# Mixing of values: where ScalarE copies a group's last turned block

### What does this kernel compute?

```python
out = jnp.einsum('bhcd,bhdn->bhcn', attn, v)          # 8 heads, 96 x 96 weights, v in 4 x 4 blocks
out = _from_blocks(out, b, HEADS, c, h1, w1, N)
out = lax.conv_general_dilated(out, proj_w, (1, 1), 'VALID', dimension_numbers=DN)   # 48 -> 48 channels
...
x = x + _L0_conv_ref(_gn(x), ...)                     # x: (2, 48, 512, 512), float32
```

### Which lines change?

`turned_out` of a group's last block leaves the end of `group` and is called in the first step of the next group, behind that step's two take copies. After the last group it is called once by itself.

```diff
@@ group(j, s, first=False, early=False), on ScalarE
                     for i in range(NB):
                         ...
                         act.wait_ge(att_done, n + 1)
                         take(0, i % 2)
                         take(1, i % 2).then_inc(taken, 1)
                         if i:
                             ...
                             turned_out(n - 1, s, i - 1)
-                    turned_out(NB * j + NB - 1, s, NB - 1)
+                        elif not first:
+                            turned_out(n - 1, 1 - s, NB - 1)
 
                 act.wait_ge(mixed_clear, 1)
                 group(0, 0, first=True, early=True)
                 ...
                     group(2 * i, 0)
                     group(2 * i + 1, 1)
+                turned_out(NB * GROUPS - 1, 1, NB - 1)
```

### What did one profiled run look like?

How to read it: one execution, slowest core, us unless ns; L and a number is a source line. 1 busy time by engine, 2 the same in 40 slices (tenths; PEclk the granted TensorE clock), 3 DMA queues, 4 the chain that set the end, 5 groups by cost and what they waited for, 6 DMA issues and landing times. The chain is left out here.

```text
span 10308.6 us, 212168 instructions
## 1 busy us (share of the span) xinstructions
PE 9246.9 (90%) x72264; PEld 8907.2 (86%) x72264; DVE 7667.8 (74%) x15533; ACT 6274.5 (61%) x11047; POOL 2990.7 (29%) x4335
## 2 busy tenths in 40 slices
PE   3999999999999998999799999999999999999100
PEld 3999999999999997777599999999999999999100
DVE  8888888777777775555577777777899987777323
ACT  3777777777777774444366668999633346666000
POOL 0000000000000000000166666666666666666000
PEclk9999999999999998999999999999999999999555
DMA  8888887666666675999888896777766657777899
GB/s 268 168 171 167 169 168 144 131 130 131 135 132 136 131 135 150 279 276 277 233 179 203 195 204 184 214 215 212 207 221 205 221 177 203 195 203 190 368 430 398
DMA packets 770603, 2101.31 MB, mean 204 GB/s; under 512 B 58976, under 2 KB 633728, under 8 KB 674256
## 3 DMA queue, kind: packets, MB, share of 16 engines
q1 hardware_dynamic: 635968, 1744.21, 66.7%
q10 hardware_dynamic: 106368, 204.76, 5.6%
q0 software_dynamic: 28160, 151.01, 5.0%
HBM read 1344.55 MB, written 754.97 MB: 204 GB/s over the span
## 5 line engine op out<-in xcount | busy, mean ns | idle before, releaser
L1509 ACT CAST hi<-rough 112x256 fp32r<-112x256 f32 x4096 | 1666.4, 407 | 1413.2 <-DVE rough L1422 1366.7
L1342 PE MATMUL scan_ps<-hi,scan_high 112*112 112x256 f32 x12264 | 2127.3, 282 | 31.2 <-ACT hi L1509 31.2
L1422 DVE SCALAR_TENSOR_TENSOR rough<-scan_ps,scan_bias,lines 112x256 f32<-112x256 f32 x4086 | 2136.5, 523 | 18.5 <-issue 13.9
L1353 PE MATMUL scan_ps_low<-lo,scan_high 112*112 112x256 f32 x12264 | 2131.6, 282 | 0.6 <-POOL lo L1454 0.5
L1348 PE MATMUL scan_ps_low<-hi,scan_low 112*112 112x256 f32 x12264 | 2123.3, 281 | 0.0
L463 PE MATMUL conv_ps<-tap_low,x_high 128*128 128x432 f32 (+2 forms) x6144 | 1904.9, 310 | 0.0
L463 PE MATMUL conv_ps<-tap_high,x_low 128*128 128x432 f32 (+2 forms) x6144 | 1903.6, 310 | 0.0
L463 PE MATMUL conv_ps<-tap_high,x_high 128*128 128x432 f32 (+2 forms) x6144 | 1880.9, 306 | 13.0 <-DVE x_edge L659 7.5
L1342 PEld LDWEIGHTS scan_ps<-hi,scan_high 112*112 112x112 f32 x12264 | 1692.5, 176 | 32.5 <-ACT hi L1509 31.9
L1353 PEld LDWEIGHTS scan_ps_low<-lo,scan_high 112*112 112x112 f32 x12264 | 1685.1, 175 | 4.6 <-POOL lo L1454 2.1
L1348 PEld LDWEIGHTS scan_ps_low<-hi,scan_low 112*112 112x112 f32 x12264 | 1688.5, 176 | 0.0
(11 more groups left out here) (140 smaller groups left out, 11611.8 us busy)
## 6 DMA issues: line engine op xcount, KB each, us to landing
raw<-x SPq DMA_DIRECT2D x764, 256.0 KB, 4.9
d_rows<-lines SPq DMA_DIRECT2D x32, 3584.0 KB, 30.1
u_cols<-lines SPq DMA_DIRECT2D x64, 1792.0 KB, 13.0
r_cols<-lines SPq DMA_DIRECT2D x32, 3584.0 KB, 24.4
lines<-u_cols SPq DMA_DIRECT2D x31, 3584.0 KB, 16.6
lines<-r_cols SPq DMA_DIRECT2D x30, 3584.0 KB, 16.4
lines<-d_rows SPq DMA_DIRECT2D x30, 3360.0 KB, 15.5
v_blocks<-xs ACTq DMA_DIRECT2D x128, 768.0 KB, 4.4
```

The lines of the kernel that those rows point to most:

```text
L1342: last = nc.tensor.matmul(ps[:, b, 0:LP], high[:, shift], hi[:, b, (k - 1) % 2, shift:shift + LP], start=shift == 0, stop=shift == 2)
L1353: last = nc.tensor.matmul(ps_low[:, b, 0:LP], high[:, shift], lo[:, b, shift:shift + LP], start=False, stop=shift == 2)
L1422: nc.vector.scalar_tensor_tensor(rough[:, b, k % 2], ps[:, b, 0:LP], bias, line(way, s, k % T, b, kept), ALU.add, ALU.add).then_inc(rough_ ...
L1509: nc.scalar.copy(hi[:, b, k % 2, 1:LP + 1], rough[:, b, k % 2]).then_inc(hi_ready[b], 1)
```

### How long did it take before?

| | |
|---|---|
| median of 3 runs | 10311.44 us (10304.63 to 10318.78) |
| the profiled execution | 10310.11 us, span 10308.6 us |
| TensorE matmul busy over the span | 90% |
| VectorE, ScalarE, GpSimd busy | 74%, 61%, 29% |
| within the mixing, 4400 to 4700 us: TensorE, VectorE, ScalarE busy | 283.79, 178.99, 130.16 us of 300 |
| there: granted TensorE clock, DMA share, rate | 1.00, 0.95, 273 GB/s |

### Faster or slower?

New time over old: 0.997, so close to no change.

The changed kernel takes 10269.65 us, the median of 22 runs (10251.51 to 10340.45); the kernel before took 10309.01 us beside it (22 runs, 10300.57 to 10326.30). The ratio is 0.997, with a 95% interval of 0.9956 to 0.9984: 39 us less by the medians. The spread has grown from 26 to 89 us: 18 runs lie at 10251.51 to 10291.34 us, four at 10333.80 to 10340.45 us, above every run of the kernel before. The run that was profiled took 10263.60 us (span 10262.0 us).

The account below looks back on a forecast made before the run. TensorE was taken to set the pace in the mixing of values, with transfers not waited for. Saving 0.92 us at each of 63 group boundaries, 58 us, gave 10253 us, range 10243 to 10284.

Parts of the forecast that it names:

- exchanging two copies of ScalarE: First step of each group in the mixing: falls from 4.96 to 4.04 us, 0.92 us at 63 boundaries, 58 us saved.
- no new wait or a small one: Transfers in the mixing: values land later at 292 GB/s a group, but TensorE waits little or not at all.
- the exchanged copy would be waited for by nobody: ScalarE's copy of the turned block runs until about 4519.65; the next turn comes only behind products of 2.22 us.
- the spare time of the transfers: Values in the mixing land 10.4 us after issue, asked for about 17 us after it: some 6 us to spare.
- The strongest way to a slower end: Transfers at their ceiling lose rate: 270 GB/s, 17.5 us a group, 0.4 us more in 63, 10337 us; slower 0.03.

### Why was the prediction right, and what it sized wrong?

The prediction was that exchanging two copies of ScalarE at the start of each group saves 0.92 us at 63 boundaries, 58 us, that the transfers would land later but cause no new wait or a small one, and that the kernel would take 10253 us (10243 to 10284). It measured 10269.65 us, within the range and faster by 39 us; the four slowest of its 22 runs (10333.80 to 10340.45 us) lie outside the range.

The main cause of the gain is the one forecast, and it is shown: before, the products of a group's second step waited 0.85 us for the take of the first, because ScalarE first copied the last turned block of the group before; with the change that wait fell from 55.9 to 1.2 us over the mixing, and the first step from 4.96 to 4.04 us, as long as the others. With half of the residual rows left out of both kernels, so that no transfer is late in either, the change took 10307.29 to 10244.97 us: 62.3 us, against 58 forecast.

That the exchanged copy would be waited for by nobody was right too: the next turn starts behind the next products, and the copy ends before those do.

The term that was mis-sized is the spare time of the transfers. The prediction took the median landing of the values, 10.4 us, from the kernel before, set it against about 17 us until they are asked for, and concluded that some 6 us were to spare at a need of 292 GB/s. By the trace of before the time until then was 18.9 us (a load issued at 4513.73 us, its products at 4532.61), and in the shorter group it is some 18 us, so more than 7 us were to spare at that landing; what failed is that the landing would stay near it. In the profiled run it did for most of the mixing, but in one stretch of some 150 us the values landed 19.1 us after issue in the median and up to 23.4 us, eight groups took 18.36 us instead of 16.16, and 17.6 us were lost, not "no new wait, or a small one". That closes the sum: 58 - 17.6 = 40.4 us, and the mixing of the profiled runs got 40.9 us shorter. The price of a wait was larger than the wait: 3.32 us without work were followed by products and a turn at a granted clock of 0.50 and 0.55, 4.20 and 1.91 us instead of 2.22 and 1.04.

What made the values late is that they share SyncE's queue with the residual rows, at a need close to the highest rate seen. In the late stretch rows issued at 4615.7 us landed 20.2 us later, which is 11.7 us after the values behind them had been issued (4624.2 us); in an undisturbed stretch it was 5.2 us (rows 4170.0 + 13.6, values 4178.4). With the values' loads issued at nearly the same moments from ScalarE's queue, the kernel took 10251.65 us (10249.24 to 10254.82), TensorE waited for no values in its profiled run, and most of what was lost came back (10244.97 us with half of the rows left out). Whether it is the place behind the rows that counts, or that three queues instead of two are at work, these runs do not tell apart. With a third of TensorE's products in the mixing left out the difference is larger: 253 to 264 GB/s and 18.2 us for a group with both loads in one queue, in the slowest of ten runs, 302 to 319 GB/s and 15.5 us with two queues, in the fastest of four. The Trainium skill, page DMA: Bandwidth & Descriptors, section Queues, rings and completion order, says that within one ring of a DMA engine descriptors are consumed in order; values that land 22.5 us after issue behind rows, and 13.4 us in a queue of their own, agree with that. Its section Rules for kernel authors says that spreading transfers over the issuing engines does not help bandwidth, and only saves issue time. Here it did help: with that third left out the median fell from 10290.42 us (ten runs) to 10199.07 us (four) once the values had a queue of their own; the measurement decides. As the fastest of the ten took 10197.16 us, the gain looks like late stretches that stay away rather than a higher limit.

The strongest way to a slower end, transfers that lose rate when they overlap more, with 10337 us, was no idle thought: four of 22 runs took 10333.80 to 10340.45 us. None of those four was profiled. That they spent much of the mixing in late stretches like the one above is argued, not shown: at 18.36 - 16.16 = 2.2 us for a late group, the 86 us between them and the fastest run would be some 39 of the 64 groups, an estimate. Open is also why the rate is lower in such a stretch while the DMA engines stay busy, and what starts and ends it.

### What carries over to other kernels?

Before an engine's wait is taken out of a stage whose DMA share stands at 0.95, work out the rate that the shorter stage asks for, and compare it with a rate that this mix of transfers has been seen to reach, not with the landing times of the slower stage: landings that leave 6 us to spare at 273 GB/s say little about 292 GB/s. Two streams that are each needed on time should not share one queue when the stage runs near its rate; here the move of one of them costs ScalarE one issue a group, and gives most of the gain that was lost, with 6 us between five runs instead of 89 us between 22. A time that spreads far more than before is a finding in itself: look for a stretch in which the stage is in another state, not for a mean cost.

### What did the runs show that was not expected?

The same transfers have two rates: 289 to 296 GB/s with the values landing in about 11 us, and a late state, 257 GB/s over eight groups in the changed kernel (the values' median landing 19.1 us) and 253 to 264 GB/s through the stage in the slowest run with a third of the products left out (22.5 us). The busy share of the DMA engines says little about the rate: 0.98 to 0.99 in the first state and 0.94 to 0.96 in that slowest run, but 0.95 in the kernel before as well, at 273 GB/s and with no value late. What grew is the time that the packets of SyncE's queue take. The queues of the changed kernel (packets, MB, share of the 16 engines; q1 is SyncE's, q0 that of GpSimd with the sums), from 4160 to 4480 us and from 4500 to 4660 us:

```profile
q1 hardware_dynamic: 11000, 62.14, 70.9%
q0 software_dynamic: 4479, 31.46, 26.3%
```

```profile
q1 hardware_dynamic: 5072, 28.44, 73.0%
q0 software_dynamic: 1956, 13.67, 23.4%
```

A MB of SyncE's loads takes 0.709 x 320 x 16 / 62.14 = 58 us of engine time in the first and, worked out in the same way, 66 us in the second; a MB of sums takes 43 and 44 us. And taking work from TensorE without more made hardly anything faster: a third of the products less gave a ratio of 0.9972 to the kernel before (the two slowest of ten runs left out), where the whole change gave 0.997.
